# A perceiver block's first attention by pairs of heads, with a split context and the queries prepared inside the first half

### What is the reference?

```python
def _L0_xattn_ref(hidden_states, encoder_hidden_states, attention_mask, Wq, bq, Wk, bk, Wv, bv, Wo, qn_w, kn_w):
    ...  # H = 256, NH = 16, NKV = 4, HD = 128, GROUPS = 4
    q = (hidden_states @ Wq + bq).reshape(b, s, NH, HD).transpose(0, 2, 1, 3)
    k = (encoder_hidden_states @ Wk + bk).reshape(b, se, NKV, HD).transpose(0, 2, 1, 3)
    v = (encoder_hidden_states @ Wv + bv).reshape(b, se, NKV, HD).transpose(0, 2, 1, 3)
    k = jnp.repeat(k, GROUPS, axis=1)
    v = jnp.repeat(v, GROUPS, axis=1)
    q = _rmsnorm(q, qn_w)
    k = _rmsnorm(k, kn_w)
    scores = jnp.einsum('bhsd,bhed->bhse', q, k) * scale
    scores = scores + attention_mask[:, None, :, :]
    probs = jax.nn.softmax(scores.astype(jnp.float32), axis=-1).astype(q.dtype)
    out = jnp.einsum('bhse,bhed->bhsd', probs, v)
    out = out.transpose(0, 2, 1, 3).reshape(b, s, NH * HD)
    return out @ Wo

...
    x = x + _L0_xattn_ref(_layernorm(x, axis=-1), ctx_2048, mask, ...)   # 2 batches, 2048 context rows
    x = x + _L0_attn_ref(_layernorm(x, axis=-1), ...)
    x = x + _L0_ffn_ref(_layernorm(x, axis=-1), ...)
    x = x + _L1_xattn_ref(_layernorm(x, axis=-1), ctx_2048, ...)
    x = x + _L1_attn_ref(_layernorm(x, axis=-1), ...)
    x = x + _L1_ffn_ref(_layernorm(x, axis=-1), ...)
```

### What was edited?

- Units go by pairs of heads: heads 0 and 1 of batch 0, heads 0 and 1 of batch 1, then heads 2 and 3. The values of both heads of a pair are made by one product with 256 columns.
- The context and the key and value weights are split into a high and a low fp32r part. From the third unit on the key projections, and from the second pair on the value projections, are three fp32r products instead of one fp32 product. The parts are made by ScalarE and GpSimd in the first four halves.
- The query of a unit is projected, normalised and turned between the tiles of the first half.
- The denominators are four columns (a product with a column of ones), their reciprocals are taken on four columns, spread over a PSUM bank by TensorE and copied to SBUF by ScalarE.
- The running maximum lies in a PSUM bank. The output projection of batch 0 stands ahead of the last unit's values. The key norms come in two parts. The order of the loads changes, and the 22 filler matmuls ahead of the second layer go.

The diff, cut to its core:

```diff
-            def key_chunks(g, b, kvh, chunks, first=False):
...
-                        last = mm(PR[t % 2][:], wkv[:, k * 2 * P:k * 2 * P + P], ctxT[:, b, k, t * GW:(t + 1) * GW],
-                                  start=(k == 0), stop=(k == KD - 1))
+            def key_chunk(n, t, parts=range(KD)):
...
+                    if n < 2:
+                        ins = mm(KP[t][:], wkvF[:, h, keys], ctxF[:, b, k, span], start=first, stop=last,
+                                 skip_group_check=True)
+                    else:
+                        mm(KP[t][:], wkvH[:, h, keys], ctxH[:, b, k, span], start=first, stop=False, skip_group_check=True)
+                        mm(KP[t][:], wkvH[:, h, keys], ctxL[:, b, k, span], start=False, stop=False, skip_group_check=True)
+                        ins = mm(KP[t][:], wkvL[:, h, keys], ctxH[:, b, k, span], start=False, stop=last,
+                                 skip_group_check=True)
...
+            def value_fill(f):
...
+                for j in range(2):
+                    dst = PR[f % 2][:, j * 2 * P:(j + 1) * 2 * P]
+                    tile = slice((2 * i + j) * P, (2 * i + j + 1) * P)
                     for k in range(KD):
-                            last = mm(PR[t % 2][:, (j - 4 * t) * P:(j - 4 * t + 1) * P], ctxT[:, b, k, j * P:(j + 1) * P],
-                                      wkv[:, k * 2 * P + P:(k + 1) * 2 * P], start=(k == 0), stop=(k == KD - 1))
+                        wide = slice(k * 2 * P + P, (k + 1) * 2 * P)
+                        if pair == 0:
+                            ins = mm(dst, ctxF[:, b, k, tile], wkvF[:, :, wide], start=first, stop=last)
+                        else:
+                            mm(dst, ctxH[:, b, k, tile], wkvH[:, :, wide], start=first, stop=False)
+                            mm(dst, ctxH[:, b, k, tile], wkvL[:, :, wide], start=False, stop=False)
+                            ins = mm(dst, ctxL[:, b, k, tile], wkvH[:, :, wide], start=False, stop=last)
...
-            def denominators(g, b):
...
-                pe.wait_ge(psumsL_ready, g + 1)
-                mm(MISC[:], onesR[:], psumsH[:], start=True, stop=False)
-                mm(MISC[:], onesR[:], psumsL[b][:], start=False, stop=True).then_inc(den_done, 1)
+            def denominators(n):
...
+                for h in range(GH):
+                    last = mm(MISC[:, h:h + 1], psums[n % 2][:, h * P:(h + 1) * P], ones[:, 0:1], start=True, stop=True)
+                last.then_inc(den_done, 1)
+
+            def spread_reciprocals(n):
+                pe.wait_ge(rden_ready, n + 1)
+                for h in range(GH):
+                    last = mm(MISC[:, h * P:(h + 1) * P], dsum[:, h:h + 1].broadcast_to([P, P]), ident, start=True, stop=True)
+                last.then_inc(rden_spread, 1)
...
+            def after_scores(n, fills):
+
+                key_chunk(n + 2, 0)
+                transpose_maxima(n + 1)
+                key_chunk(n + 2, 1, [0])
+                spread_maxima(n + 1)
+                key_chunk(n + 2, 1, [1])
+                key_chunk(n + 2, 2)
+                key_sums(n + 2, 0)
+                key_chunk(n + 2, 3)
+                key_sums(n + 2, 1)
+                for i, f in enumerate(fills):
+                    value_fill(f)
+                    if i < 2:
+                        key_sums(n + 2, 2 + i)
...
+            key_chunk(0, 0)
+            key_chunk(0, 1)
+            project_query(0)
+            key_chunk(0, 2)
+            key_sums(0, 0)
+            key_chunk(0, 3)
+            key_sums(0, 1)
+            turn_query(0)
...
+            for m in range(NV):
+                score_tile(0, 2 * m)
+                if m + 1 < NG:
+                    project_query(m + 1)
+                score_tile(0, 2 * m + 1)
+                value_fill(m)
+                if m:
+                    turn_query(m)
+            after_scores(-1, [])
+
+            for n in range(NG - 2):
                 for j in range(NT):
...
+                    if j == NT - 2:
+                        denominators(n)
+                    value_tile(n, j)
+                    score_tile(n + 1, j)
+                spread_reciprocals(n)
+                first = NV * (n // 2 + 1) + NV // 2 * (n % 2)
+                after_scores(n, range(first, first + NV // 2))
...
+            project_heads(0, range(0, 4))
+            transpose_maxima(n + 1)
+            project_heads(0, range(4, 6))
+            spread_maxima(n + 1)
+            project_heads(0, range(6, NH)).then_inc(proj_done, 1)
+            project_heads(1, range(0, NH // 2))
+            for j in range(NT):
+                value_tile(n + 1, j)
+            denominators(n + 1)
+            spread_reciprocals(n + 1)
...
-            turn(hx, 2, PAUSES[0])
+            turn(hx, 2)
```

On VectorE and GpSimd (cut to what is new in order):

```diff
+            def running_max(n, j):
...
+                nc.vector.tensor_tensor(M[:] if j == NT - 1 else MB[:], S[:, 0, :] if j == 1 else MB[:], S[:, j, :],
+                                        ALU.max).then_inc(max_step, 1)
...
+            def reciprocals(n):
+                dve.wait_ge(den_done, n + 1)
+                nc.vector.reciprocal(dsum[:], MISC[:, 0:GH]).then_inc(rden_ready, 1)
...
+            def half(n, between=lambda j: None):
+
+
+                for j in range(NT):
+                    score_tile(n + 1, j)
+                    if j >= 2:
+                        running_max(n + 1, j - 1)
+                    between(j)
+                if n >= 0:
+                    reciprocals(n)
+                running_max(n + 1, NT - 1)
+                if n >= 0:
+                    outputs(n)
+                reduce_maxima(n + 1)
...
+            def query_scale(u):
+
+                pool.wait_ge(q_var, u + 1)
+                rsqrt(qrstd[:, u, :], qvar[:, u, :], GH).then_inc(q_rstd, 1)
+                pool.wait_ge(q_rstd, u + 1)
+                tokens = q_tok[:, u % 3, :].rearrange("p (h d) -> p h d", h=GH)
+                nc.gpsimd.tensor_tensor(tokens, tokens, qrstd[:, u, :].unsqueeze(2).broadcast_to([P, GH, P]),
+                                        ALU.mult).then_inc(q_scaled, 1)
...
+            for u in range(1, NG):
+                query_scale(u)
+                if u >= 4:
+                    context_low(1, u - 4)
+            half(-1, lambda: (weights_low(0), context_low(0, 0)))
+            half(0, lambda: (context_low(0, 1), context_low(0, 2)))
+            half(1, lambda: (context_low(0, 3), weights_low(1)))
```

More of the change, by code:

```diff
@@ L106, in perceiver @@
     with ctx:
-        ctxT = at("ctxT", [P, B, KD, SE], AT_CTX)
+        ctxF = at("ctxF", [P, B, KD, SE], AT_S1)
+        ctxL = at("ctxL", [P, B, KD, SE], AT_S1, F32R)
+        ctxH = at("ctxH", [P, B, KD, SE], AT_CTX, F32R)
         S = at("S", [P, NT, GW], AT_S0)
-        q_tok = at("q_tok", [P, B, NH, P], AT_S0)
+        V = [at(f"V{i}", [P, NT, 2, P], AT_V + i * 16 * KB) for i in range(2)]
+        QF = at("QF", [P, B, NKV, GW], AT_QH)
+        OT = at("OT", [P, B, NKV, GW], AT_QH)
+        KH, KL = (at(n, [P, SE], AT_QL + i * 8 * KB, F32R) for i, n in enumerate(("KH", "KL")))
@@ new lines, in perceiver @@
+        maskT = at("maskT", [P, NT, P], AT_MASK)
+        K = at("K", [P, 2, GW], AT_K2)
+        K2 = at("K2", [P, 2, GW], AT_K2 + 4 * KB)
+        M = at("M", [P, GW], AT_M)
+        psums = [at(f"psums{i}", [P, GW], AT_M + (1 + i) * 2 * KB) for i in range(2)]
+        QH, QL = (at(n, [P, GW], AT_M + (3 + i) * 2 * KB, F32R) for i, n in enumerate(("QH", "QL")))
+        wq = at("wq", [P, KD, NH * P], AT_CTX)
+        bq = at("bq", [P, NH * P], AT_V + 16 * KB)
+        q_tok = at("q_tok", [P, 3, GW], AT_V + 24 * KB)
@@ L111, in perceiver @@
+        qsq = at("qsq", [P, GW], AT_V + 30 * KB)
         cdec = at("cdec", [P, SE], AT_S0 + 16 * KB)
         cprod = at("cprod", [P, SE], AT_S0 + 24 * KB)
[L116 to L131, removed]
@@ L330, in _ @@
+            load_context(0)
             sp.dma_start(maskT[:].rearrange("p t n -> p (t n)"), a["maskT"]).then_inc(in_mask, 16)
[L331 to L337, removed]
@@ new lines, in weights_low, with half @@
+            def weights_low(hp):
+                pool.wait_ge(wkv_high, hp + 1)
+                nc.gpsimd.tensor_tensor(wkvL[:, :, 0:KD * 2 * P], wkvF[:, :, 0:KD * 2 * P], wkvH[:].bitcast(F32),
+                                        ALU.subtract).then_inc(wkv_low, 1)
+            def half(n, splits=lambda: None):
+                keys = n + 2 < NG
+                if keys:
+                    query_low(n + 2)
+                    for t in range(NC - 1):
+                        key_low(n + 2, t)
+                    key_norms(n + 2, 0)
+                    key_low(n + 2, NC - 1)
+                sum_probs(n + 1, range(1, 2))
+                if keys:
+                    key_norms(n + 2, 1)
+                sum_probs(n + 1, range(2, NT if n < NG - 2 else NT // 2))
+                splits()
@@ L447, in norms @@
+            for n in range(2, NG - 1):
+                half(n)
```

(285 more changed lines are left out.)

498 lines of the change are left out of this document (235 added, 263 removed).

### What did one profiled run look like?

One profiled execution on the slowest core, in us unless ns is written; L12 is line 12 of the kernel. 1 busy time (PEld: TensorE's weight loads), 2 busy tenths in 40 slices (PEclk: granted clock), 3 DMA queues, 4 the chain that ended last, 5 costly groups with the idle time before them and its releaser, 6 DMA issues.

```text
span 729.9 us, 10186 instructions
## 1 busy us (share of the span) xinstructions
PE 682.6 (94%) x3474; PEld 514.1 (70%) x3474; DVE 536.8 (74%) x827; ACT 296.9 (41%) x559; POOL 334.7 (46%) x211
## 2 busy tenths in 40 slices
PE   7979899999999999999999999899888988999997
PEld 4476765867667586675856578787744667999997
DVE  2898879798797978979699745456656736766764
ACT  1633333607245071542704122155123643555552
POOL 0482394866938579394872212053100302553540
PEclk8989999999999999999999999999999999999999
DMA  9500000000000000000233090510520011344400
GB/s 323 209 0 2 1 14 2 1 0 2 14 0 0 0 13 1 0 0 0 70 161 129 1 388 1 231 58 0 196 107 1 0 40 50 131 174 158 143 20 14
DMA packets 12078, 48.49 MB, mean 66 GB/s; under 512 B 1808, under 2 KB 2064, under 8 KB 10768
## 3 DMA queue, kind: packets, MB, share of 16 engines
q1 hardware_dynamic: 10896, 46.34, 17.0%
q10 hardware_dynamic: 1152, 1.77, 0.7%
HBM read 47.84 MB, written 0.26 MB: 66 GB/s over the span
## 4 chain that ended last, share of the span: by engine, by line
PE 76%; DVE 15%; issue 4%; ACT 2%; DMA 1%; POOL 1%; DVEq 0%; SPq 0%; ACTq 0%
PE ps L1298 13%; PE ps L1277 9%; PE ps L1259 6%; PE ps L1475 6%; PE ps L1477 5%; PE ps L1476 5%; PE ps L1413 4%; PE ps L1290 4%; PE ps L1291 4%; PE ps L1292 4%; PE ps L1244 2%; PE ps L1458 2%; PE ps L1379 2%; PE ps L1281 2%; DVE M L836 2%
## 5 line engine op out<-in xcount | busy, mean ns | idle before, releaser
L411 POOL TENSOR_TENSOR psums<-psums,S 128x512 f32<-128x512 f32 x104 | 148.9, 1432 | 9.1
L1298 PE MATMUL ps<-S,V 128*128 128x512 f32 x256 | 128.8, 594 | 1.4 <-ACT S L533 1.4
L846 DVE SCALAR_TENSOR_TENSOR S<-ps,krstd,maskT 128x512 f32<-128x512 f32 x128 | 93.4, 740 | 28.6 <-POOL krstd L390 24.1
L836 DVE TENSOR_TENSOR M<-M,S 128x512 f32<-128x512 f32 x112 | 104.5, 933 | 0.4
L1290 PE MATMUL ps<-QH,KH 128*128 (+1 forms) x128 | 97.0, 758 | 1.5 <-DVE S L846 1.5
L1277 PE MATMUL ps<-wkv,ctxT 128*128 128x128 f32 x512 | 86.6, 297 | 0.2 <-ACT K L515 0.2
L419 POOL TENSOR_TENSOR KL<-K,KH 128x512 fp32r<-128x512 f32 x32 | 49.0, 1536 | 80.7 <-ACT K L515 80.7
L872 DVE TENSOR_TENSOR S<-S,ps 128x512 f32<-128x512 f32 x128 | 77.2, 681 | 10.4 <-PE ps L1311 10.4
L470 POOL TENSOR_TENSOR guL<-gu,guH 128x1408 fp32r<-128x1408 f32 x16 | 51.5, 3217 | 64.4 <-ACT guH L655 64.4
L533 ACT ACTIVATE S<-S 128x512 f32<-128x512 f32 x128 | 71.4, 622 | 6.8 <-DVE S L872 6.8
L1277 PEld LDWEIGHTS ps<-wkv,ctxT 128*128 128x128 f32 x512 | 68.8, 195 | 1.5 <-ACT K L515 1.0
(11 more groups left out here) (242 smaller groups left out, 1400.3 us busy)
## 6 DMA issues: line engine op xcount, KB each, us to landing
gu<-in_gu SPq DMA_DIRECT2D x16, 704.0 KB, 4.3
w<-in_w SPq DMA_DIRECT2D x1, 4608.0 KB, 13.9
dn<-in_down SPq DMA_DIRECT2D x12, 384.0 KB, 3.3
ctxT<-in_ctxT SPq DMA_DIRECT2D x8, 512.0 KB, 13.2
wo<-in_wo SPq DMA_DIRECT2D x2, 2048.0 KB, 10.7
d<-in_d SPq DMA_DIRECT2D x1, 2304.0 KB, 19.8
wq<-in_wq SPq DMA_DIRECT2D x4, 512.0 KB, 10.6
wsw<-in_wsw SPq DMA_DIRECT2D x1, 2048.0 KB, 7.4
```

The lines of the kernel that those rows point to most:

```text
L411: nc.gpsimd.tensor_tensor(psums[b][:], S[:, 0, :] if j == 1 else psums[b][:], S[:, j, :], ALU.add).then_inc(psum_step, 1)
L836: nc.vector.tensor_tensor(M[:], S[:, 0, :] if j == 1 else M[:], S[:, j, :], ALU.max).then_inc(max_step, 1)
L846: nc.vector.scalar_tensor_tensor(out=S[:, j, :].rearrange("p (h q) -> p h q", h=GH), in0=SC[j % 3][:].rearrange("p (h q) -> p h q", h=GH), ...
L1298: last = mm(PO[:], V[b][:, j, :], S[:, j, :], start=(j == 0), stop=(j == NT - 1))
```

### How long did it take before?

| what | value |
| --- | --- |
| time, median of three | 729.89 us |
| the profiled execution: its own time, its span | 731.7 us, 729.9 us |
| PE busy | 682.6 us (94%) |
| DVE busy | 536.8 us (74%) |
| ACT busy | 296.9 us (41%) |
| POOL busy | 334.7 us (46%) |
| steady halves, 93.70 to 138.40 us and 138.40 to 182.70 us | PE busy throughout, granted clock 1.00 |
| 0 to 26.60, 26.60 to 58.90, 58.90 to 93.70 us | PE busy 22.08, 26.00, 31.29 us; granted clock 0.87, 0.89, 0.95 |
| filler matmuls before the second layer | 4.91 us from 419.05 us |

### Did it help?

The kernel now needs 0.86% more time.

The changed kernel took 736.04 us (735.32 to 737.03), against 729.1 us before on the same chip: a ratio of 1.0086, 95% interval 1.0065 to 1.0108. It is slower by 0.9%. The forecast was 718 us.

What follows compares the result with a forecast made beforehand. TensorE was taken to bound the first attention. Six units 5 us, start 5 us and end 3 us, less 1 us for the clock, made 12 us: 718 us, range 702 to 730 us.

Steps and rivals of the forecast that it cites:

- What bounds it: TensorE, between the units: First attention: the chain of waits from 119.41 us to the next unit's values at 138.37 us is TensorE's matmuls.
- Keys and values as fp32r products save 3.6 us a unit: Between units, for six units: key projections 5.6 instead of 7.0 us, values 6.6 instead of 8.8 us.
- The reciprocals cost TensorE about 2.6 us a unit: Between units: TensorE newly waits for the last scores, about 1.7 us, and spends 0.9 us spreading the reciprocals.
- The key sums got no term: they stay at 0.12 us a column: Between units: key sums counted at about 0.12 us beside each of 16 value tiles, with no change forecast.
- The tiles are left alone: A unit's 16 tiles, 1.56 us apart (0.86 us value product, 0.70 us score products), were to stay unchanged.
- Steady work begins near 88 us, 5 us earlier: Start: query projections move inside the first half, eight steps of 6 to 7 us from near 24 us; before, 93.74 us.
- The end gains 3 us: End of the attention: about 3 us less, from projection moved ahead of the last values and short reciprocals.
- The fillers cost 1 us by the clock: Without the 22 filler matmuls ahead of the second layer, the clock may cost 1 us.
- The rival that I named, a slow loop in the first half: First half's four-engine loop takes 9 us a step: steady work near 108 us, kernel about 738 us; slower overall 0.11.

### Why was the prediction wrong?

The forecast was 12 us faster; the kernel became about 7 us slower. The main cause of the slowdown is the column form of the denominators: with them put back as rows (a 512-column reciprocal on VectorE, no spreading, and the key pieces ahead of the maxima as before), and all the rest of the change kept, the kernel took 721.2 us instead of 736.0 us, 14.9 us less and 1.1% faster than before the change; 12.6 us of this lie in the attention itself. With the columns kept and only the key pieces put ahead of the spreading it took 731.4 us, so part of the price is the order. Against it stands the split into fp32r parts, which does what it was forecast to do: with it taken out the kernel took 755.8 us. The one ate what the other won.

The forecast had the price of the columns in its sum. It failed at what it had not: key sums and tiles, 1.7 us a unit; and at the start and the end. By the traces the six units came out 5.7 us longer instead of 5 us shorter (a miss of 10.7 us), the start gained 2.4 instead of 5 us, the end missed by 4.6 us and the clock by 0.9 us, and the layers behind gave 1.5 us back.

- **What bounds it: TensorE, between the units.** Right. Removing a wait by order alone took 1.23 us from a unit, removing the spreading as well 2.2 us, adding projection work put 2.38 us on it. Only with the rows back does another engine begin to show: the stretch between two units took 17.03 us where 16.7 us had been expected, from 171.57 us its chain runs through ScalarE's key pieces and exponentials, and TensorE waits 0.28 us for them at 177.2 us.
- **Keys and values as fp32r products save 3.6 us a unit.** Right, and a little too low: keys took 5.6 us as forecast, values 6.0 us instead of the forecast 6.6 us (0.12 us a product of 256 columns, not 0.14).
- **The reciprocals cost TensorE about 2.6 us a unit.** Right in sum: 1.51 us of waiting (forecast 1.7) and 1.16 us of spreading (forecast 0.9). I saw this price, weighed it against the split, and expected 0.9 us a unit to remain. The maxima, spread the same way, took 1.16 instead of 0.9 us too, which the sum did not have.
- **The key sums got no term: they stay at 0.12 us a column.** This step failed. The price came from columns that stood singly between value products. The change puts four together, and four take 0.79 us: 3.2 us a unit instead of 1.9 us. That is 1.25 us, more than the whole gain that I expected of a unit. The neighbours' type is not the reason: with nothing split, a row of four between fp32 products took the same 0.79 us. No run put the sums back between the products.
- **The tiles are left alone.** This failed too: they took 25.80 us a unit instead of 25.36 us, with four denominator columns where two fp32r products had been. In sum a unit became 0.6 us longer, where I had 0.9 us shorter: about 9 us in six units.
- **Steady work begins near 88 us, 5 us earlier.** It began at 91.34 us, and between 91.27 and 92.77 us in the four other traces whose kernels do the first query alike, so the gain lies between 1.0 and 2.5 us. The eight steps of the first half took 47.4 us, just under the forecast 6 to 7 us each, but the first score came at 30.96 us and not near 24 us. Two GpSimd operations on the first query took 6.0 us beside VectorE's context products; with the context products moved away they took 2.1 us, and the first score came at 28.00 us. The other 4 us stay open: the forecast gave its 24 us without a working. Then the first steady half lost the rest, 47.38 us instead of the 44.96 us of a later unit. Its first tiles ran from 91.30 to 96.20 us at a granted clock of 0.65, after TensorE had stood still for 1.12 us waiting for a key piece: a score product takes 0.42 us there, at 1.2 GHz, and 0.23 us behind it, at 2.4 GHz. By an estimate from that clock (35% of 4.9 us) this cost 1.7 us. A further 0.34 us TensorE waited, before 115.33 us, for GpSimd's sums of the exponentials. The value products of the second unit began at 138.72 us, against 138.37 us before.
- **The end gains 3 us.** It lost 1.6 us (from the seventh unit's first value product to the last projection 60.55 instead of 58.91 us). TensorE waits less there than before, 2.3 us (1.53, 0.28 and 0.51) against 3.1 us (1.65 for VectorE's last sum and 1.44 for an exponential). What is new is the spreading of reciprocals, twice 1.16 us, and the denominator columns in the tiles. The chain of waits after, at its end:

```profile
417.51 0.80 PE ps L1462 x8
...
418.57 1.17 PE ps L1468 x8
...
419.77 0.61 ACT psums L605
...
420.47 0.70 DVE OT L943
...
421.19 0.73 ACT OT L611
...
421.97 2.01 PE ps L1543 x8
```

  The projections that used to run beside the last reciprocal are now done ahead of the last values. Between the spreading (418.57 us) and the last heads (421.97 us) the chain runs through ScalarE's copy, VectorE's product and ScalarE's bias, and TensorE has eight products of 1.73 us left to do beside it. Rows alone do not mend this: with them put back the same stretch took 60.00 us, and TensorE waited 3.3 us in the chain of the last reciprocal (3.37 us), which before the change ran beside those projections.
- **The fillers cost 1 us by the clock.** It was 1.9 us at that place: the turning and the projections took 1.13 and 6.88 us; with the fillers put back they took 0.53 and 5.43 us. In the other traces without the fillers the projections took 6.86 to 8.40 us, so the price varies. Further on the third layer's first products ran 0.43 us apart before the change and 0.23 us after it, which gave back most of this. No run shows that the change brought it about: with the order alone altered, and no fillers, they ran 0.43 us apart again.

The rival that I named, a slow loop in the first half, is not what happened: the loop was as fast as forecast.

### What carries over to other kernels?

A short operation that the limiting engine waits for is not cheaper than a long one that runs beside it: 3.35 us on VectorE cost TensorE nothing while key products filled the time, and its short replacement cost TensorE 2.7 us a unit, 1.5 us of waiting because it stood ahead of them and 1.2 us of spreading. Behind the last values, where no work was left to fill the time, the long one cost TensorE 3.3 us. When work moves into a row of its own kind, take its price from a row that stands like that, not from one interleaved with longer work. And put whatever does not depend on a short chain through other engines between its two ends: here that alone was worth 1.2 us a unit.

### What did the runs show of the hardware?

- A product with one column costs what stands around it: 0.12 us between value products, 0.20 us in a row of four (0.79 us for eight records, 0.10 us each). The Trainium skill, TensorE: Matmul & The Clock Gate, section LDWEIGHTS (loading the stationary operand), gives a weight load a time that goes by its columns, by its formula 107 ns for 128 (an estimate). In the trace the records of such a row stand 99 ns apart, while a load itself is recorded with 200 ns and overlaps the next. That fits a load being what is left to pay when the product has one column, but no run shows it.
- Two GpSimd operations that ran beside a VectorE product with two SBUF inputs ended 0.9 us after it: the four-column power took 3.17 us beside a context product of 2.29 us that started at the same 19.31 us, and 1.01 us alone. The Trainium skill, SBUF — State Buffer, section SBUF: two separate sides, says that such a pair contends and that whichever starts first holds the ports for its whole instruction. The run that moved the context product agrees, and shows both orders: there the product started 0.34 us behind a GpSimd subtraction and took 3.07 instead of 2.29 us, and the next subtraction, started while the product ran, took 2.08 instead of 1.26 us. The running maximum points the same way: with its accumulator in PSUM one maximum took 689 ns on average, where with both inputs in SBUF and GpSimd's sums beside it, it had taken 933 ns on average and 673 ns at the least.
- Behind a pause of TensorE of 4.7 us the granted clock of the next 8.9 us was 0.72, and projections of 5.43 us took 6.88 us.
